# Expert steps placed one slot sooner among the key-score pairs of an attention and mixture-of-experts kernel

### What is the reference?

```python
x = L0_attn_x
xn = _layernorm(x)
s = attention0(xn)      # 32 heads of 8, 8 key-value heads, rotary, causal softmax
g = _silu(experts(xn))  # 16 experts, 4 for each token, 256 -> 2*256 -> 256, biases
x = x + s * g
xn = _layernorm(x)
s = attention1(xn)      # 16 heads of 16, causal softmax
g = _silu(gated(xn))    # 256 -> 704 -> 256, integer weights with scales
x = x + s * g

# in experts(xn), for each expert:
a = jnp.minimum(h[..., ::2], LIMIT)
b = jnp.clip(h[..., 1::2], -LIMIT, LIMIT)
act = a * jax.nn.sigmoid(ALPHA * a) * (b + 1.0)
y = jnp.einsum('emi,edi->emd', act, w2) + b2[:, None, :]
```

### What does the change do?

One expert step is added at tick 31, between the first two key-score pairs, and the one at tick 61 is taken out. So the expert steps that came at ticks 33 to 60 each come one place earlier in the list of slots, on all engines alike; before tick 31 and after tick 61 nothing moves. Between pairs 0 and 1 there is now the transpose of block 5's activations (L819); its second product (L831) comes at tick 33, before pair 2; the first product of block 7 comes at tick 36, before pair 4; and so on. `LAST_AT` had a step at tick 31 of its own and stays as it was.

```diff
     EXPERTS_AT = {1: 1, 2: 1, 4: 1, 7: 2, 9: 1, 11: 1, 13: 2, 15: 1, 17: 1, 19: 2, 21: 1, 23: 1, 25: 2, 27: 1, 28: 1,
-                  29: 4, 33: 2, 36: 1, 39: 1, 41: 2, 43: 1, 45: 1, 48: 2, 51: 1, 54: 1, 57: 2, 60: 1,
-                  61: 1, 62: 2, 63: 1, 64: 1, 65: 2, 66: 2, 68: 1, 69: 1}
+                  29: 4, 31: 1, 33: 2, 36: 1, 39: 1, 41: 2, 43: 1, 45: 1, 48: 2, 51: 1, 54: 1, 57: 2, 60: 1,
+                  62: 2, 63: 1, 64: 1, 65: 2, 66: 2, 68: 1, 69: 1}
 
     LAST_AT = {**{t: n for t, n in EXPERTS_AT.items() if t <= 29}, 31: 1, 33: 2, 34: 1, 36: 1, 38: 1, 40: 1,
                41: 1, 57: 1, 60: 1, 63: 1, 66: 1}
```

### Where does the old version spend its time?

How to read it: one execution, slowest core, us unless ns; L and a number is a source line. 1 busy time by engine, 2 the same in 40 slices (tenths; PEclk the granted TensorE clock), 3 DMA queues, 4 the chain that set the end, 5 groups by cost and what they waited for, 6 DMA issues and landing times. The chain is left out here.

```text
span 1122.1 us, 18502 instructions
## 1 busy us (share of the span) xinstructions
PE 985.4 (88%) x5215; PEld 609.8 (54%) x5216; DVE 667.6 (59%) x1675; ACT 430.4 (38%) x856; POOL 301.9 (27%) x547
## 2 busy tenths in 40 slices
PE   1976798898898898898998997699999999999997
PEld 0732454554554554554554553376776667667665
DVE  7476472572572572583572583576867667686772
ACT  2325225335325325326325333134443343443333
POOL 5014225225125224225225215312211211222000
PEclk9775899998998998999999997699999999999999
DMA  8621011110110111111111115101101110110000
GB/s 284 242 106 47 28 45 40 42 49 28 47 44 33 47 43 33 44 46 34 47 44 33 47 35 182 49 20 43 34 28 34 33 34 24 42 34 28 20 10 11
DMA packets 36653, 59.16 MB, mean 53 GB/s; under 512 B 7080, under 2 KB 30592, under 8 KB 36112
## 3 DMA queue, kind: packets, MB, share of 16 engines
q1 hardware_dynamic: 27840, 26.17, 7.1%
q0 software_dynamic: 6864, 18.75, 6.0%
q10 hardware_dynamic: 1920, 13.89, 3.2%
HBM read 41.26 MB, written 16.91 MB: 52 GB/s over the span
## 5 line engine op out<-in xcount | busy, mean ns | idle before, releaser
L811 PE MATMUL bank<-large,expert_work 128*128 x316 | 153.5, 609 | 0.0
L1322 DVE TENSOR_SCALAR expert_work<-bank 128x256 f32<-128x256 f32 x79 | 33.5, 424 | 173.0 <-PE bank L811 173.0
L1277 DVE TENSOR_REDUCE nmax<-ring 128x2 f32<-128x512 f32 (+1 forms) x192 | 119.7, 681 | 2.0 <-PE ring L700 1.2
L937 ACT ACTIVATE shared<-ring 128x1024 f32<-128x1024 f32 x96 | 95.8, 1024 | 62.6 <-PE ring L759 30.0
L973 ACT ACTIVATE expert_work<-expert_work 128x256 f32<-128x256 f32 x79 | 33.0, 417 | 173.0 <-DVE expert_work L1322 173.0
L1670 PE MATMUL bank<-xnT,large 128*128 128x256 f32 (+1 forms) x384 | 92.9, 381 | 0.0
L831 PE MATMUL bank<-w,expert_work 128*128 x316 | 87.2, 400 | 0.0
L441 POOL DMA_INDIRECT rows_in<-normed_rows,rows_no x79 | 82.7, 1046 | 15.6 <-issue 8.6
L811 PEld LDWEIGHTS bank<-large,expert_work 128*128 128x128 f32 x316 | 59.0, 195 | 45.0 <-issue 39.5
L437 POOL COPY rows_no<-block_tokens 128x1 uint32 (+1 forms) x79 | 15.5, 196 | 248.1 <-PE bank L637 235.2
L521 POOL TENSOR_SCALAR_AFFINE_SELECT shared<-shared 128x512 f32<-128x512 f32 (+1 forms) x90 | 77.7, 879 | 0.0
(11 more groups left out here) (267 smaller groups left out, 2083.4 us busy)
## 6 DMA issues: line engine op xcount, KB each, us to landing
expert_rows<-expert_work SPq DMA_DIRECT2D x77, 128.0 KB, 1.8
large<-in_w ACTq DMA_DIRECT2D x2, 4096.0 KB, 20.2
w<-in_w ACTq DMA_DIRECT2D x2, 2048.0 KB, 10.1
attention_rows<-s_sb SPq DMA_DIRECT2D x9, 256.0 KB, 2.1
large<-attention_rows SPq DMA_DIRECT2D x9, 256.0 KB, 2.7
normed_rows<-w SPq DMA_DIRECT2D x8, 256.0 KB, 18.2
out_x<-dout SPq DMA_DIRECT2D x8, 256.0 KB, 2.2
shift<-nmaxT SPq DMA_DIRECT2D x96, 6.0 KB
```

What stands on the lines that cost most here:

```text
L811: ins = pe.matmul(HB[:], rowsT[:, c * P:(c + 1) * P], w1[:, c, bass.ds(e * 2 * I, 2 * I)], start=False, stop=(c == KC - 1))
L937: act.activation(dst, PAIR[slot].rearrange("p (g n) -> p g n", g=2), ACT.Exp, scale=float(HD0) ** -0.5).then_inc(s["probs"], 1)
L1277: V.tensor_reduce(dst, src, AX.X, ALU.max, negate=True).then_inc(s["row_max"], 1)
L1322: V.tensor_scalar(gate, HB[:, 0:I], LIMIT, 0.5, ALU.min, ALU.mult).then_inc(s["gate_in"], 1)
```

### How fast was the old version?

| | |
|---|---|
| median of 3 runs | 1119.91 us (1113.23 to 1120.07) |
| profiled execution: its time, its span | 1123.84 us, 1122.1 us |
| TensorE busy | 985.4 us, 88% |
| VectorE busy | 667.6 us, 59% |
| ScalarE busy | 430.4 us, 38% |
| GpSimd busy | 301.9 us, 27% |
| mean granted TensorE clock | 0.944 of full speed |

### What happened to the run time?

Faster: a run takes 1.6% less time than it did.

The changed kernel takes 1098.93 us in the median of 6 runs (1092.15 to 1104.01), beside 1113.24 us for the kernel before in 6 runs (1111.83 to 1120.07). The ratio of the two is 0.9842, with a 95% interval of 0.981 to 0.9875: faster by 1.6%. The profiled execution of the changed kernel took 1097.70 us, its span is 1096.0 us and its mean granted clock 0.955; TensorE is busy 970.1 us, 89% of the span.

A forecast was written before the change was run, and what follows sets the result against it. TensorE was taken to bound the batches, busy 75.7 of 82.5 us. 1119.9 less 9 us (clock) and 8.7 us (waits) gave 1102 us, stated as 1104, with 8 chances in 10 for 1093 to 1119.

The forecast's parts named there:

- The term for the waits: TensorE's waits before second products, six batches: 0.90 and 0.81 us go, about 0.6 us new; 1.45 us each, 8.7 us.
- The term for the clock: Right after pairs 0 to 3 in the middle batches: all three clock falls go, 3.0 us each, 9 us.
- The way to the other side: Pairs 9 to 11: clock falls there in most batches, 3 us each; about 1125 us; slower by over 1%: 0.06.

### Why was the prediction right in the sum, and where its terms were off?

The forecast was 1104 us (1093 to 1119), faster by over 1%; the kernel took 1098.93 us where the one before took 1113.24, ratio 0.9842. The sum foreseen was 1119.9 us, the median of three runs of the kernel before, less 9 us from the clock and 8.7 us from waits. That the forecast came to about 5 us is in part luck. In six runs the kernel before took 1113.24 us, 6.7 us less than the base of the sum, and the clock gave less than the 9 us that were taken off; the two errors nearly cancelled. From 1113.24 the same two terms give 1095.5 us.

**The main cause is the waits in ScalarE's queue.** TensorE's second expert product needs ScalarE's copy of the turned activations. Where the transpose comes after a key-score pair, the copy queues behind one more exponential of about 1.0 us. The change turns the activations of blocks 6 and 8 before a key-score pair instead of after it, and the waits of 0.90 and 0.81 us before their products go. A batch without a fall of the clock shrinks from 82.35 to 80.5 us, six times 1.85 us, so 11.1 of the 14.3 us gained. The proof is the kernel in which only these two transposes came a tick earlier: its batches without a fall take 80.45 us, and it ran in 1103.65 us, beside 1113.48 us for the kernel before.

**The term for the waits was right in mechanism and too small in size.** It was put at 1.45 us a batch and measured at 1.85. The forecast charged 0.6 us for a new wait at the product that now stands before pair 2; that wait did not come, because the transpose between pairs 0 and 1 puts the copy behind one exponential only. With the transpose put back after pair 1 and all else as changed, the product did wait, 1.35 us, and a batch took 81.33 us.

**The term for the clock was a step that failed as argued.** It took one trace of the kernel before, with three falls of 3.0 us after the first four pairs of a batch (0 to 3), as the rule, and took the transpose between pairs 0 and 1 as their cure. Neither holds. In a second trace of the kernel before there was no fall after pair 3 and two of 1.6 and 1.2 us after pair 8, and that execution took 1106.13 us against 1123.84. And with that transpose moved alone the clock fell after pair 3 in four of six batches, and the kernel took 1126.24 us, 1.0% more than before (1.0103, 1.007 to 1.0135). The forecast had leaned on the last batch, which has the transpose in that place and kept clock 1.00 from 669 to 673 us. But that stretch ends before the batch's pair 2, where the middle batches had not yet fallen either, and the last batch's clock fell to 0.51 at 681.9 us. In both traces of the changed kernel it fell earlier in that batch, before pair 3, and stood at 0.50 for 13.6 us in one. The first trace of the kernel before also had a fourth fall, of 1.3 us in batch 6, which the forecast did not count.

**Still the clock adds to the gain.** In two traces of the changed kernel none of 12 batches falls; in two of the kernel before 6 of 12 do, for 10.5 us in one and about 3 us in the other. So the falls are worth some 3 to 10 us of an execution, beside the 11.1 us of the waits; of the gain of the medians, 3.2 us are left for them. The part of the clock in the medians is an estimate by difference, and it rests on few traces. The whole order is the only one without falls in the middle batches: with the three transposes moved and no large product, a batch without a fall took 80.6 to 80.67 us, but three of six batches fell and the kernel took 1109.07 us, 10 us more than the change. With only the transposes of blocks 6 and 8 moved, three of six fell, for 1.7 us each; its four runs (1099.35 to 1107.97 us) overlap those of the changed kernel (1092.15 to 1104.01), so what the rest of the change adds to these two is 4.7 us by the medians and not settled. With the second product of block 5 before pair 2 and everything behind it as before, the falls only went from after pair 3 to after pair 4, in five of six batches, and the kernel took 1127.02 us.

**The way to the other side**, that the clock would fall at pairs 9 to 11, where a large product was taken out, did not come about: none of the six middle batches of the changed kernel fell there.

**What stays open.** Why one order brings falls and another none is not shown. The same order up to pair 4 fell there in three of six batches in one trace of the kernel before, in none in another, and in none where only later transposes had moved. Nor is it settled whether the place in the order decides or the time: with the transpose put back after pair 1 the falls began 7.1 to 7.7 us into a batch, as in the kernel before, though another product stood there. What is seen is that the falls come in or right behind key-score pairs, whose products use 32 of the 128 rows, or right behind waits, and that large products between pairs 1 and 2, 3 and 4, and 8 and 9, with the transpose between 0 and 1, go with no fall in the middle batches. The Trainium skill, "TensorE: Matmul & The Clock Gate", Part 1, under "What's actually happening", says of the start of a kernel that the number of matmuls that run at the lower clock varies from run to run of the same kernel. That is the warm-up and not a fall in mid-kernel; the two traces of the kernel before show such a variation there too, with falls in four batches in one and in two in the other.

### What carries over to other kernels?

In a queue that serves two streams, ask behind what the short copy stands that the busiest engine waits for: turning the order of one small transpose and one pair took a whole wait of 0.8 to 0.9 us out of each place. Before a term is put on clock falls, look at more than one execution, and don't credit a single move with holding the clock: here every part tried alone still had falls, two made the kernel slower, and only the full order had none in 12 middle batches. When one stretch is the evidence that an order holds the clock, read it up to the place where the others fell. Compare batches without falls with each other first; that gave each part's worth to about 0.1 us, where whole times differed by 10 us from run to run.

### What did the hardware show that was not expected?

The cost of a fall depends on how long it lasts and on what runs in it. After pair 3 in the kernel before, the clock was at 0.51 from 251.8 to 258.7 us, over the expert products of two steps, and the batch took 3.1 us more. After pair 8 it was at 0.50 from 606.8 to 610.2 us, and such falls cost 1.2 to 1.8 us. With the second product of block 5 before pair 2 and all behind it as before, falls as long as the first cost 2.1 us: there a part of the lost time came back as shorter waits of TensorE (0.35 us instead of 0.91 before the next second product). The lower clock is 0.50, which is 1.2 GHz, and the four matmuls of a second product take 1.91 us instead of 1.03 us. Moving a transpose of 0.4 us, which uses all 128 rows, in among the key-score pairs with 32 rows, with nothing else moved, made the kernel slower (1126.24 us); its one trace has four falls in six batches after pair 3, where the two traces of the kernel before had three and none.
